# A decoder layer on one core: another order of work ahead of the FFN, other PSUM banks for the late units, and centering moved out of the FFN's tiles

## The edit

Six things change together.

- The order of calls on TensorE, ScalarE and VectorE ahead of the FFN is another one: TensorE takes the r projections of units 2 and 3 early and their k and v projections late, and the router's logits in two halves; ScalarE and VectorE take units 0 and 1 further before they take on units 2 and 3.
- The late units' k and v projections change PSUM banks (k in bank 1, v in bank 2, plus 4 for unit 3), and so what they wait for; logits and transposed gates get a bank for each half of the tokens.
- `center_x(2)` and `center_x(3)` move from tiles 2 and 3 to the place before tile 2; `sums(0)`, which zeroes the accumulators, moves behind them.
- `center_x1`, four matmuls with `cen`, becomes `add_x1`, two matmuls with minus one half of the identity: x1 is centered already.
- Setting the tiles: GpSimd computes `xwp` and `xup` first and adds to `keepw` itself; VectorE makes only `fall`, and earlier.
- ScalarE loads its Silu table ahead of its first wait.

```diff
-            return {"k": 2, "v": 1, "r": 2}[what] + 4 * (u - 2) if what in "kvr" else u
+            return {"k": 1, "v": 2, "r": 2}[what] + 4 * (u - 2) if what in "kvr" else u
...
@@ GpSimd, exp_of_w: xwp and xup first, and at the end
+                for c in range(CH):
+                    g_ = slice(UNIT_SEQS * c, UNIT_SEQS * (c + 1))
+                    nc.gpsimd.tensor_scalar(keepw[:, g_, 1:PAD], keepw[:, g_, 1:PAD], ew[:, c:c + 1], None,
+                                            ALU.add).then_inc(s["keepw"], 1)
...
@@ ScalarE
-            act.wait_ge(s["consts"], 4)
+            act.preload_act_table_set("silu_and_others")
             silu_r(0)
             exp_ln()
+            act.wait_ge(s["consts"], 4)
             relus1(0)
             exps1(0)
-            keep_wo()
             relus1(1)
             exps1(1)
+            keep_wo()
             silu_r(1)
             exp_ln()
             square1(0)
             first_rstd(0, 0)
-            square1(1)
-            first_rstd(0, 1)
+            keep_r(2)
             act.wait_ge(s["ew"], EW)
             exps2(0)
+            square1(1)
+            first_rden2(0)
+            first_rstd(0, 1)
+            upper_w(0, 0, 1)
+            square2(0)
+            keep_r(3)
             exps2(1)
+            first_rstd(1, 0)
+            first_rden2(1)
+            upper_x2(0)
             keep_k(2)
-            first_rden2(0)
-            upper_w(0, 0, 1)
+            upper_w(1, 1, 1)
             keep_v(2)
-            first_rden2(1)
-            upper_w(1, 1, 1)
-            square2(0)
-            first_rstd(1, 0)
+            square2(1)
+            exps1(2)
+            first_rstd(1, 1)
             keep_k(3)
-            square2(1)
-            first_rstd(1, 1)
-            keep_r(2)
-            upper_x2(0)
             upper_x2(1)
-            exps1(2)
-            upper_w(2, 2, 2)
             router_exp(0)
             keep_v(3)
+            upper_w(2, 2, 2)
             exps1(3)
-            keep_r(3)
...
@@ VectorE
             mix(0, 1)
+            set_fall()
             diff(1)
             mix_kv(1)
             mix_r(1)
-            set_tiles()
             scans1(0)
             invert1(0)
             weigh1(0)
             times_r(0)
             scans1(1)
-            invert1(1)
+            invert1(1, [0])
+            norm1(0)
+            invert1(1, [1])
             weigh1(1)
             times_r(1)
-            mix_kv(2)
-            norm1(0)
-            norm1(1)
             scan_q(0)
             denominator2(0)
             value_ee(0)
             scan_p(0)
-            mix_kv(3)
             numerator2(0)
-            scan_q(1)
-            denominator2(1)
             rden2_error(0)
             num2_newton(0)
             quotient2(0)
+            norm1(1)
+            mix_kv(2)
+            scan_q(1)
+            denominator2(1)
+            norm2(0)
             value_ee(1)
             scan_p(1)
             numerator2(1)
             rden2_error(1)
             num2_newton(1)
             quotient2(1)
-            norm2(0)
+            rest_x2(0)
+            mix_kv(3)
             relus1(2)
-            rest_x2(0)
+            scans1(2)
             norm2(1)
+            router_a(0)
+            rest_x2(1)
             relus1(3)
-            rest_x2(1)
-            router_a(0)
-            scans1(2)
             router_b(0)
             invert1(2)
             scans1(3)
+            weigh1(2)
+            times_r(2)
...
@@ TensorE
-            def center_x1(u):
+            def add_x1(u):
                 pe.wait_ge(s["x1"], CH * (u + 1))
-                through(bank(u, "o"), cen,
-                        lambda k: unit(u).x1[:, UNIT_SEQS * k:UNIT_SEQS * (k + 1), 1:PAD], True)
+                pe.wait_ge(s["cen"], 2 + CH)
+                for c in range(CH):
+                    mm(pc(bank(u, "o"))[:, c, :], halfI[:, :],
+                       unit(u).x1[:, UNIT_SEQS * c:UNIT_SEQS * (c + 1), 1:PAD], start=(c == 0), stop=False)
...
             project_k(0)
             project_v(0)
+            project_k(1)
+            project_r(0)
             fold_out()
             center_x(0)
-            project_r(0)
-            project_k(1)
             project_v(1)
-            pe.wait_ge(s["wo"], 2)
-            project_r(1)
             center_x(1)
             project_out(0)
             variance(0, 0)
-            project_k(2)
+            project_r(1)
+            project_r(2)
+            add_x1(0)
             project_out(1)
             variance(0, 1)
-            project_v(2)
-            center_x1(0)
-            project_k(3)
-            center_x1(1)
-            project_r(2)
-            project_v(3)
+            project_r(3)
             center_y(0)
             variance(1, 0)
-            project_r(3)
+            add_x1(1)
+            project_k(2)
+            project_v(2)
+            route(0, range(TH // 2))
             center_y(1)
             variance(1, 1)
-            route(0)
+            project_k(3)
+            project_v(3)
+            route(0, range(TH // 2, TH))
...
                 if n == 2:
-                    center_x(2)
                     project_out(2)
                 if n == 3:
                     variance(0, 2)
-                    center_x(3)
                     project_out(3)
...
             up(0, 0, 0, 0)
             up(1, 0, 0, 0)
-            pe.wait_ge(s["zeros"], 1)
-            sums(0, start=True, stop=False)
             turn_gates(0)
-            pe.wait_ge(s["kept_r"], 2 * CH)
+            pe.wait_ge(s["kept_v"], 2 * CH)
             up(0, 1, 1, 0)
             up(1, 1, 1, 0)
+            center_x(2)
+            center_x(3)
+            pe.wait_ge(s["zeros"], 1)
+            pe.wait_ge(s["gateT"], 1)
+            sums(0, start=True, stop=False)
```

More of the change, by code:

```diff
@@ L56, in build @@
         cen = sb("cen", [P, CH, DIM])
+        halfI = sb("halfI", [P, P])
         wo = sb("wo", [P, CH, DIM])
@@ L149, in build @@
         s_wp = [sem(f"wp{i}_in") for i in range(2)]
-        names = """consts pads zeros cen ew tiles wo_ps wo dx rmixed silu_r kvmixed k_proj v_proj r_proj
+        names = """consts pads zeros cen ew fall keepw wo_ps wo dx rmixed silu_r kvmixed k_proj v_proj r_proj
             kept_k kept_v kept_r relu_k e2 e1 e1z e2v num1 den1 rden1 wkv y1 o_proj kept_z x1 xs
@@ L167, in need @@
                 eng.wait_ge(sm, n)
-        EW, TILES_SET = 30, 3 * CH
+        EW = 30
         block = es.enter_context(nc.Block())
@@ L225, in exp_of_w @@
                 done = itertools.count(1)
+                pool.wait_ge(s_vec, 16)
+                nc.gpsimd.tensor_scalar(xwp[:, :], vec[:, XW, :], 0.0, -1.0, ALU.max,
+                                        ALU.mult).then_inc(s["ew"], 1)
+                pool.wait_ge(s["ew"], next(done))
                 def times(out, a, b):
@@ L234, in affine @@
                     pool.wait_ge(s["ew"], next(done))
-                pool.wait_ge(s_vec, 16)
+                nc.gpsimd.tensor_tensor(xup[:, :], vec[:, XU, :], xwp[:, :],
+                                        ALU.subtract).then_inc(s["ew"], 1)
+                pool.wait_ge(s["ew"], next(done))
                 nc.gpsimd.tensor_scalar(ew_s[:, :], vec[:, XW, :], 0.0, -100.0, ALU.min,
@@ L268, in shift_x1 @@
                 if u == 0:
-                    pool.wait_ge(s["tiles"], TILES_SET)
+                    pool.wait_ge(s["fall"], 2 * CH)
                 pool.wait_ge(s["x1"], CH * (u + 1))
@@ L391, in square1 @@
                 un, op = unit(u), pc(bank(u, "o"))
+                act.wait_ge(s["wo"], 2)
                 act.wait_ge(s["o_proj"], u + 1)
@@ L430, in router_out @@
                     act.wait_ge(s_rows, 16)
-                nc.scalar.activation(gateT[:, :], ps[0:EXPERTS, 2, :],
+                nc.scalar.activation(gateT[:, :], ps[0:EXPERTS, 1 + hf, :],
                                      ACT.Copy).then_inc(s["gateT"], 1)
@@ L642, in scans1, with invert1 @@
                                              ALU.mult, ALU.add).then_inc(s["num1"], 1)
-            def invert1(u):
+            def invert1(u, cs=range(CH)):
                 un = unit(u)
                 dve.wait_ge(s["den1"], u + 1)
-                for c in range(CH):
+                for c in cs:
                     nc.vector.reciprocal(un.den1[:, c, :], un.den1[:, c, :]).then_inc(s["rden1"], 1)
@@ L706, in rest_x2, with set_fall @@
                                         ALU.subtract).then_inc(s["x2l"], 1)
-            def set_tiles():
+            def set_fall():
                 dve.wait_ge(s["pads"], 5)
-                dve.wait_ge(s["ew"], EW)
+                dve.wait_ge(s["ew"], 1)
                 for c in range(CH):
                     nc.vector.tensor_scalar(drop[:, :], ones[:, :], xwp[:, c:c + 1], None,
-                                            ALU.mult).then_inc(s["tiles"], 1)
-                    dve.wait_ge(s["tiles"], 3 * c + 1)
```

(43 more changed lines are left out.)

## The computation

```python
# 1: recurrent attention (per channel, over the steps)
xs = shift(x)                                # the step before, zero at the start
k, v = mix(x, xs, tmk) @ Wk.T + bk, mix(x, xs, tmv) @ Wv.T + bv
r = silu(mix(x, xs, tmr)) @ Wr.T + br
a, b = e1 * a + e2 * v_t, e1 * b + e2        # t = max(u + k_t, w); e1 = exp(-w - t); e2 = exp(u + k_t - t)
x1 = layernorm(x + ((a / b) * r) @ Wo.T + bo)
# 2: WKV recurrence (per channel, over the steps), keys x1, values ctx
y = (A * p + E * v_t) / (A * q + E)          # p, q, o carried in log form
x2 = layernorm(x1 + y)
# 3: mixture of 32 experts, the 8 best per token, inner width 96
gate = top8(softmax(x2 @ router_w.T)), normalized to sum 1
f = sum_e gate[e] * ((silu(x2 @ wg[e]) * (x2 @ wu[e])) @ wd[e])
out = layernorm(x2 + f)
```

## Baseline

| | before |
|---|---|
| median of 3 runs | 348.49 us (348.31 to 349.58) |
| the profiled execution | 349.12 us |
| its span | 347.3 us |
| TensorE busy | 293.5 us (85%) |
| VectorE busy | 220.3 us (63%) |
| ScalarE busy | 169.8 us (49%) |
| GpSimd busy | 116.7 us (34%) |

### Its profile

How to read it: one execution, slowest core, us unless ns; L and a number is a source line. 1 busy time by engine, 2 the same in 40 slices (tenths; PEclk the granted TensorE clock), 3 DMA queues, 4 the chain that set the end, 5 groups by cost and what they waited for, 6 DMA issues and landing times.

```text
span 347.3 us, 3849 instructions
## 1 busy us (share of the span) xinstructions
PE 293.5 (85%) x1206; PEld 232.6 (67%) x1206; DVE 220.3 (63%) x344; ACT 169.8 (49%) x280; POOL 116.7 (34%) x99
## 2 busy tenths in 40 slices
PE   0994748674869999888899798999999999999972
PEld 0883537563658887666678676888778788888851
DVE  4899489808996255788952978636643844454443
ACT  0845064327225386574547473635457545544323
POOL 6600163103012246635332423425442554444200
PEclk9998787876769999999999989999999999999997
DMA  6700001100072112221213131583322142224001
GB/s 186 279 0 1 2 2 45 45 0 0 9 276 83 52 59 63 73 69 72 87 45 93 45 91 46 181 252 97 106 71 91 54 130 91 92 91 151 0 0 60
DMA packets 13120, 27.71 MB, mean 80 GB/s; under 512 B 1520, under 2 KB 4208, under 8 KB 12976
## 3 DMA queue, kind: packets, MB, share of 16 engines
q1 hardware_dynamic: 12576, 27.27, 24.6%
q10 hardware_dynamic: 528, 0.24, 0.3%
HBM read 26.32 MB, written 1.18 MB: 79 GB/s over the span
## 4 chain that ended last, share of the span: by engine, by line
PE 44%; DVE 13%; ACT 10%; issue 4%; DVEq 0%; ACTq 0%
PE ps L1126 25%; PE ps L1137 13%; PE ps L1056 3%; DVE ps L820 2%; DVE sg L814 2%; ACT hh L448 2%; PE ps L1237 2%; ACT L443 2%; DVE hl L826 1%; ACT L451 1%; ACT ps L443 1%; DVE slot L676 1%; DVE slot L756 1%; DVE slot L727 1%; ACT whi L439 1%
## 5 line engine op out<-in xcount | busy, mean ns | idle before, releaser
L262 POOL TENSOR_TENSOR wlo<-raw,whi 128x768 fp32r<-128x768 f32 x48 | 93.7, 1954 | 169.1 <-ACT whi L439 169.1
L1126 PE MATMUL ps<-x2h,whi 128*128 128x512 f32 x192 | 79.0, 411 | 5.4 <-DVE sg L814 3.7
L1126 PE MATMUL ps<-x2l,whi 128*128 128x512 f32 x192 | 77.8, 405 | 0.0
L448 ACT ACTIVATE hh<-ps 128x512 fp32r<-128x512 f32 x48 | 28.6, 596 | 75.5 <-DVE ps L820 75.5
L1126 PE MATMUL ps<-x2h,wlo 128*128 128x512 f32 x192 | 62.1, 406 | 1.2 <-POOL wlo L262 1.2
L820 DVE TENSOR_TENSOR ps<-ps,sg 128x512 f32<-128x512 f32 x48 | 33.4, 695 | 45.5 <-PE ps L1126 45.2
L826 DVE TENSOR_TENSOR hl<-ps,hh 128x512 fp32r<-128x512 f32 x48 | 33.1, 689 | 36.5 <-ACT hh L448 36.2
L439 ACT ACTIVATE whi<-raw 128x768 fp32r<-128x768 f32 x48 | 40.3, 839 | 31.6 <-PE ps L1137 27.1
L1126 PEld LDWEIGHTS ps<-x2h,whi 128*128 128x128 f32 x192 | 37.3, 194 | 15.2 <-issue 4.5
L1126 PEld LDWEIGHTS ps<-x2h,wlo 128*128 128x128 f32 x192 | 37.0, 194 | 10.9 <-POOL wlo L262 2.0
L1137 PE MATMUL ps<-hh,whi 128*128 128x512 f32 x96 | 39.8, 415 | 4.9 <-DVE hl L826 4.9
(11 more groups left out here) (137 smaller groups left out, 358.8 us busy)
## 6 DMA issues: line engine op xcount, KB each, us to landing
raw<-in_experts SPq DMA_DIRECT2D x48, 384.0 KB, 3.0
gates<-gate_rows SPq DMA_DIRECT2D x16, 256.0 KB, 4.0
x<-in_xT SPq DMA_DIRECT2D x4, 256.0 KB, 6.3
ctx<-in_ctxT SPq DMA_DIRECT2D x1, 1024.0 KB, 10.0
wp<-in_wproj SPq DMA_DIRECT2D x1, 768.0 KB, 7.8
out<-dx SPq DMA_DIRECT2D x1, 512.0 KB, 3.6
out<-dx SPq DMA_DIRECT2D x2, 256.0 KB, 2.4
wp<-in_wproj SPq DMA_DIRECT2D x1, 256.0 KB, 6.4
```

The source lines that it names most:

```text
L262: nc.gpsimd.tensor_tensor(wlo[i % SLOTS][:, :], raw[i % 2][:, :], whi[i % SLOTS][:, :].bitcast(f32), ALU.subtract).then_inc(s["w_lo"], 1)
L448: nc.scalar.activation(hh[i][:, :], ps[:, 5 + 2 * i, :], ACT.Copy).then_inc(s["hh"], 1)
L1126: last = mm(ps[:, 4 + 2 * i + which, :], part[w_][:, a:a + P], x_[:, k, hf * HT:(hf + 1) * HT], start=(m == 0), stop=(m == len(parts) - 1))
```

## Forecast, written ahead of the run

Ahead of the third tile a chain through all engines with in-order queues binds, then TensorE; 8.5 us won by that tile's start plus 3 behind it, about 11.5 us, give 337 us, with 329.5 to 344.5 us eight times in ten.

## Measured

Faster: a run takes 4.2% less time than it did.

| | before | after |
|---|---|---|
| median of 4 runs on the same chip | 348.40 us (348.01 to 349.58) | 333.91 us (333.46 to 334.56) |
| span of the profiled execution | 347.3 us | 331.6 us |
| TensorE busy | 293.5 us (85%) | 282.6 us (85%) |
| VectorE busy | 220.3 us (63%) | 218.7 us (66%) |

The ratio is 0.958, with a 95% interval of 0.9552 to 0.9608: 14.5 us faster. The two profiled spans lie 15.7 us apart, since the profiled execution of the old kernel was one of its longer ones (349.12 us) and that of the changed kernel its shortest (333.46 us).

The account below looks back on a forecast made before the run.

Parts of the forecast that it names:

- The waits won: VectorE's two waits ahead of the FFN, 15.9 us: two thirds won, last rest of x2 at about 72 us.
- The start of the FFN's third tile: Third tile starts at about 90 instead of 98.72 us, 8.5 us won, after TensorE's "up" products, centerings, transposes and zeros.
- the price of the four "up" products: TensorE ahead of the third tile: 2.90 us for six matmuls, so 11.6 us for four products.
- The gain behind it: From the third tile on: of 7.3 us less TensorE work, 3 us counted as won, the rest becoming idle time.
- the prediction's opening statement: From the third tile on, the FFN is bound by TensorE; no size given.
- The idle time it cited: TensorE idles 7.4 us between 140 and 200 us, where other engines set the pace and savings become idle time.

## Afterwards

### Why the prediction was right

The forecast was 337 us from 348.49 us, faster; 333.91 us were measured, within its range of 329.5 to 344.5 us. The mechanism held; one term was mis-sized, and another came out right in size partly by luck.

**The main cause is the order ahead of the FFN: long waits in which one engine's list had work for late units ahead of what units 0 and 1 needed.** TensorE had the k projection of unit 2 ahead of unit 1's output product, and the r projection of unit 3 ahead of unit 1's second centering product. The first stood 5.08 us until VectorE had written its input, the second 2.19 us until ScalarE had copied unit 3's k out of the PSUM bank that both use. With only these two calls moved back in the old kernel, it took 339.8 us against 348.6 us beside it: 8.8 of the 14.5 us. With the whole change except the moved centerings of x (these put back into their tiles), the kernel took 337.0 us: the order, the banks and the rest are worth 11.6 us against the old kernel beside it, the moved centerings 3.1 us. The Trainium skill, "TensorE: Matmul & The Clock Gate", "Step-by-step: what each phase is for", says that matmuls stay in program order; the traces agree: the output product that started at 39.49 us behind the waiting projection started at 34.98 us with the projection out of its way.

**The waits won, right.** The prediction gave the change two thirds of VectorE's two longest waits, 6.59 us before unit 1's first normalization and 9.33 us before the rest of x2 (the low part of the FFN's input), and set the last rest of x2 at about 72 us instead of 81.89 us; it came at 72.56 us. (Two thirds of 15.9 us are 10.6 us, which would give 71.3 us.) New waits formed, as expected, but small: VectorE's waiting from 20 us to the first gate multiplication fell from 17.2 to 6.0 us.

**The start of the FFN's third tile, mis-sized.** The prediction set it at about 90 us; it came at 85.97 us, 12.75 instead of 8.5 us earlier. The term that failed is the price of the four "up" products ahead of it, 2.90 us each, 11.6 us in all. That figure was read from a place where the old kernel's clock was at its lower level (0.50 granted from 98.72 to 101.40 us); in the same trace two of the four took 1.47 us each. In the profiled execution of the changed kernel these products ran at the higher level, 73.50 to 76.4 and 77.89 to 80.8 us, about 5.8 us in all, and the two centerings took 3.62 instead of 4.9 us. TensorE was then ready ahead of VectorE's first gate multiplication and waited 1.11 us for it: the tile's start is set by VectorE, not by TensorE's work as the prediction had it. With the centerings put back two of the four products ran mostly at the lower level and TensorE still waited 4.18 us, so their price did not set the start there either.

**The gain behind it, right in size, wrong in place.** TensorE had 7.3 us of work less from the third tile on, by the prediction's sum (4.9 us of centering, 2.4 us by the halved product with x1, both from lower-clock rows); it counted 3 of them, because TensorE idled 7.4 us between 140 and 200 us. 2.98 us were won (15.73 less 12.75 us), and that is partly luck. They all lie in the third tile, where the old kernel had a centering and ran it and the "up" product at the lower clock: 8.99 us from the tile's start to its second "up" product against 6.01 us now. Behind that both kernels take 239.6 us to the end, and so does the old kernel with the two calls moved. So the prediction's opening statement, that TensorE binds the FFN from the third tile on, does not hold for the tiles where work was taken off TensorE. The idle time it cited lies behind the halved products (132.42 and 138.83 us in the old kernel), where the old kernel's TensorE waited 0.25 us and not at all; the waits of 1.10 and 0.51 us that take up the saving came with it. With the full product put back the kernel took 334.06 us, so halving it is worth nothing that the runs can tell. The moved centering of unit 3 is another case: with both centerings put back, it cost its 1.73 us in the fourth tile, where the changed kernel waits 1.49 us for ScalarE's squares.

Not taken apart is the remainder between 339.8 us (two calls moved) and 337.0 us (all but the moved centerings). The traces place it ahead of the third tile, which starts at 90.18 us in the one and 85.96 us in the other: 2.46 us up to the router's start, and 1.8 us between it and the first gate multiplication, where VectorE has less work of unit 2. Of these 4.2 us the profiled spans keep 4.0 us (338.5 and 334.5 us), the medians 2.8 us. One part is visible that the prediction put at nothing: setting the tiles no longer stands between VectorE's mixes and unit 0's first scan. Here is that scan in the old kernel and then in the changed one; it starts 1.2 us earlier (1.9 us between the two runs compared here, 18.13 and 16.22 us). How much of that reaches the end was not measured.

```profile
18.46 1.22 DVE L630 TENSOR_TENSOR_SCAN slot<-slot,slot 128x512 f32<-128x512 f32 x1
```

```profile
17.26 1.22 DVE L638 TENSOR_TENSOR_SCAN slot<-slot,slot 128x512 f32<-128x512 f32 x1
```

### What to carry to other kernels

When engines with in-order lists feed one another, look at each long wait and ask what stands ahead of the awaited instruction in the releaser's list. Work for a later unit whose input is late belongs behind it, and moving one call can be worth more than removing work. Work taken off an engine pays only where that engine is not waiting just behind it; put movable work into a wait instead. A price read beside an idle stretch can hold the lower TensorE clock: look for the same instruction in a busy stretch, too.

### What the runs showed of the hardware

**Idle time of TensorE can cost twice.** Six matmuls of 128x512 took 1.46 us to the next product after 1.11 us of idle time, and 2.69 us after 4.18 us of it; the granted clock was 1.00 in the one stretch and 0.50 in the other, the levels of 2.4 and 1.2 GHz. Eight matmuls of 128x256 took 1.89 us in a busy stretch and up to 3.78 us behind waits. Filling a wait can pay for itself: with the full product with x1 put back, unit 1's output product right behind it took 1.99 us after 1.37 us of idle time (clock 1.00), where the changed kernel took 3.26 us after 2.23 us (clock 0.60). In these two executions the faster product made up for the 0.86 us more; the kernel's time did not change. The Trainium skill, "TensorE: Matmul & The Clock Gate", "What's actually happening", says that the clock follows how busy TensorE has been recently; these rows agree. The last wait alone does not fix the level, though. With the centerings put back, TensorE's list is the same up to the four "up" products ahead of the third tile; the first of them began within 0.01 us of the changed kernel's, after the same 1.51 us of idle time, but from 74.3 to 77.9 us the granted clock was 0.53, against 1.00 in the changed kernel. A price at one level in one execution is therefore not certain in the next.

**Two of VectorE's operations stretch beside GpSimd's.** In the timelines of the kernel after, a 0.43 us operation takes 1.60 us, and a 0.69 us one 2.29 us, while GpSimd is in its subtraction of 128x768. The operation just before the first, which reads PSUM, takes its usual time. Here is VectorE, then GpSimd:

```profile
51.32 0.41 DVE L681 SCALAR_TENSOR_TENSOR slot<-ps,slot 128x256 f32<-128x256 f32 x1
51.76 1.60 DVE L684 SCALAR_TENSOR_TENSOR slot<-slot 128x256 f32<-128x256 f32 x1
...
56.47 2.29 DVE L767 TENSOR_TENSOR slot<-slot,slot 128x512 f32<-128x512 f32 x1
```

```profile
50.80 2.28 POOL L268 TENSOR_TENSOR wlo<-raw,whi 128x768 fp32r<-128x768 f32 x1
56.29 1.93 POOL L268 TENSOR_TENSOR wlo<-raw,whi 128x768 fp32r<-128x768 f32 x1 [3.21 <-ACT whi L446]
```

Both stretched operations end within 0.6 us after GpSimd's, so they look held until it is done. The Trainium skill, "SBUF — State Buffer", "Who interferes with whom", has such a lock between the two engines for operations with two SBUF inputs; these rows agree with it, though no run here took GpSimd's work away. The second stretch lies on the chain to unit 1's second centering product, so by estimate at most 1.6 us (2.29 less 0.69 us) could still be had there; this was not tried.
